# Cross-attention and mixture-of-experts layer on one core: the order in which sixteen SBUF-to-SBUF copies of the keys are issued

## The chip, the cores and the metric

The kernel runs on one core of a Trainium2 chip. The metric is the device time of one execution in microseconds (us), lower is better.

## What is computed

Thirty-two batch elements of 100 tokens of width 128 attend to 1444 context rows each, with 16 heads of width 8, and then go through a layer of eight experts of which each token uses two. Cut to what matters:

```python
def reference(x, ctx, mask, W_q, W_k, W_v, W_o, gate_w, w1, w2):   # x [32,100,128], ctx [32,1444,128]
    n = layernorm(x)
    q, k, v = heads(n @ W_q.T), heads(ctx @ W_k.T), heads(ctx @ W_v.T)      # 16 heads of 8
    a = exp(clip(q @ k.T / sqrt(8), -50, 50)); a = a / a.sum(-1)
    x = x + merge(a @ v) @ W_o.T
    z = layernorm(x)
    p = softmax(z @ gate_w); the two best experts of a token, weights renormalised
    return x + sum(weight * (gelu(z @ w1[e]) @ w2[e]) for the two best e)
```

## The kernel before

The program is written by engine, with semaphores by hand. After a prologue for batch element 0 (a "batch" below), `attend` runs 32 times, once per batch, and then the experts' stage begins.

**A batch on TensorE.** The scores of a batch are 48 matmuls (12 tiles of 128 keys by 4 groups of 4 heads), three to a chunk, so 16 chunks (`score_chunk`, L676). Step c of a batch computes chunk c+1 of the same batch; step 15 computes chunk 0 of the next one. ScalarE takes the exponential of each chunk (L886), VectorE clips it (L1041), and TensorE weighs the values with it (`weigh_values`, L688) some steps later. Between them each step has one piece of preparation for the next batch or of finishing of the batch before, in the order of `STEPS`: turn and project the context for the keys (L600, L605) in steps 0 to 5, finish the attention of the batch before, project queries and values, rank.

**The keys.** The projected keys `k_full` are split on VectorE into `k_hi`, a copy in the type F32R (L944), and the remainder `k_lo` (L946), each 128 partitions by 1536 columns: heads lie along partitions, a group of four heads being one quarter of 32 partitions. The scores matmul wants, for each group g of heads, a stationary operand with 128 rows that holds that group's hi, lo, hi and lo parts one under another. This is `k_stack[p]`, of 128 partitions by 4 groups by 1536 columns, in two buffers p. It is filled by `stack_keys`: sixteen DMAs on SyncE's queue, each of 32 partitions by 6144 bytes, from quarter g of `k_hi` or `k_lo` to quarter t of `k_stack[p][:, g]`. Quarter t takes `k_hi` for even t and `k_lo` for odd t.

**What orders this.** SyncE runs `during(b, p)` once per batch: it waits until the batch before is through its last step, loads the context two batches ahead, writes filler rows to HBM (L397), waits until the last of three `k_split` steps is done (after step 5 or 6 of the batch), and issues the sixteen DMAs for the next batch (`stack_keys(1 - p)`, issued at L406). Each adds 16 to `k_stacked`. TensorE waits for all of them in step 15, ahead of chunk 0 of the next batch:

```python
elif not last_one:
    pe.wait_ge(q_stacked, b + 2)
    pe.wait_ge(k_stacked, KD * (b + 2))      # KD = 16 * 16
    pe.wait_ge(exp_ready, CHUNKS * b + c)
    score_chunk(1 - p, 0)
```

VectorE waits for the same count before it overwrites `k_hi` in the next batch. For the first batch the stack is filled in the prologue, and TensorE waits for it ahead of `score_chunk(0, 0)`.

Of the kernel before, what the change touches and what calls it, by code (L numbers as in the profile page):

```python
# [32 lines left out]
F32 = mybir.dt.float32  # L33
# [15 lines left out]
def xattn_moe(nc, x, ctx, mask, W_q, W_k, W_v, W_o, gate_w, w1, w2, out):  # L49
# [7 lines left out]
    GROUPS = 4  # L57
# [86 lines left out]
    with es:  # L144
        def sb(name, shape, dt=F32):
            return es.enter_context(nc.sbuf_tensor(name, shape, dt))
# [4 lines left out]
        def sem(name):  # L151
            return es.enter_context(nc.semaphore(name))
# [25 lines left out]
        k_hi = sb("k_hi", [P, TILES * P], F32R)  # L178
        k_lo = sb("k_lo", [P, TILES * P], F32R)
        k_stack = [sb(f"k_stack{p}", [P, GROUPS, TILES * P], F32R) for p in range(2)]  # L180
# [113 lines left out]
        k_stacked = sem("k_stacked")  # L294
# [79 lines left out]
        def _(sp):  # L374
# [12 lines left out]
            for h in range(2):  # L387
                part = slice(0, QB) if h == 0 else slice(QB, B)
# [11 lines left out]
            def stack_keys(p):  # L400

                R = HG * DH
                for n in range(4 * GROUPS):
                    t, g = (0, 2, 1, 3)[n % 4], (0, 2, 1, 3)[(n + n // 4) % 4]
                    part = (k_hi, k_lo)[t % 2]
                    sp.dma_start(k_stack[p][t * R:(t + 1) * R, g, :].bitcast(F32),  # L406
                                 part[g * R:(g + 1) * R, :].bitcast(F32)).then_inc(k_stacked, 16)

            sp.wait_ge(cleared, 3)
            sp.wait_ge(k_split, KSTEPS)  # L410
            stack_keys(0)
            sp.wait_ge(fill_step, 2)
            sp.dma_start(expert_rows[E * CAP:E * CAP + P, :], fill[:]).then_inc(spare_rows_filled, 16)
            fill_rows(0)

            def during(b, p):

                if later(b):
                    sp.wait_ge(scores_ready, CHUNKS * b)
                    carry_wait(sp, sp_passed)  # L420
                if not (isinstance(b, int) and b + 2 >= B):
                    sp.wait_ge(scratch_filled, scratch_step(b, 0))
                    load_ctx(b + 2, p)
                fill_rows(b + 1)
                sp.wait_ge(k_split, KSTEPS * (b + 2))
                stack_keys(1 - p)
# [866 lines left out]
```

## Time and profile before

| | us |
|---|---|
| three runs | 1182.84, 1183.20, 1185.88 |
| their median | 1183.2 |
| the profiled execution: its time | 1185.88 |
| the profiled execution: its span | 1183.8 |
| TensorE busy in the span | 1074.1 |
| VectorE, ScalarE, GpSimd busy | 823.5, 750.1, 257.2 |
| hardware DMA queue, share of 16 engines | 49.6% |

The span is what the trace covers; the time of the execution has 2.1 us more around it. The trace numbers below are of that one execution, which is the slowest of the three by 2.7 us.

### The profile page before, as it was taken

To read this page: it belongs to the slowest core of one execution; us is meant where nothing else is said; L and a number is where in the kernel's file an instruction comes from. 1 tells how busy PE (TensorE), PEld (TensorE's weight loads), DVE (VectorE), ACT (ScalarE), POOL (GpSimd) and SP (SyncE) were. 2 spreads that over 40 slices of the span, in tenths; PEclk is the share of its full clock that TensorE was granted. 3 is DMA by queue.
4 is the path that set the end of the run, shared out by engine and by line. 5 is a ranking of instruction groups with operands and counts; after the bars stand their busy time and mean duration, and the time that the engine had idled before them with its cause. 6 is when DMAs were issued, how large, how long until landed. Compare 5 with 4: busy or idle time off the path is not lost.

```text
span 1183.8 us, 31043 instructions
## 1 busy us (share of the span) xinstructions
PE 1074.1 (91%) x10734; PEld 778.5 (66%) x10735; DVE 823.5 (70%) x2083; ACT 750.1 (63%) x959; POOL 257.2 (22%) x325
## 2 busy tenths in 40 slices
PE   4699999999999999999999999999999999689990
PEld 3466666666666666666666666666666666389990
DVE  3667777777777777777777777777777777634443
ACT  2476676677667667776766766766767767434440
POOL 2801111111111111111111111111111111235554
PEclk8799999999999999999999999999999999789995
DMA  5555555555555555555555555555555548022225
GB/s 142 153 131 149 151 150 149 149 149 148 142 143 133 139 146 149 149 149 141 138 140 139 139 138 138 138 138 139 144 149 149 149 124 237 23 59 65 63 56 166
DMA packets 89011, 159.58 MB, mean 135 GB/s; under 512 B 13793, under 2 KB 66021, under 8 KB 88981
## 3 DMA queue, kind: packets, MB, share of 16 engines
q1 hardware_dynamic: 84084, 152.55, 49.6%
q0 software_dynamic: 4896, 6.63, 2.0%
q8 instruction: 18, 0.29, 0.1%
q14 instruction: 13, 0.10, 0.0%
HBM read 36.83 MB, written 22.08 MB: 50 GB/s over the span
## 4 chain that ended last, share of the span: by engine, by line
PE 71%; DVE 12%; ACT 5%; issue 4%; DMA 3%; SPq 2%; ACTq 0%; DVEq 0%; POOL 0%; POOLq 0%
PE o_sum L688 20%; PE scores L676 18%; PE scratch L619 7%; PE scratch L605 7%; PE scratch L600 5%; PE scores L792 4%; PE scores L803 4%; ACT k_full L853 4%; DVE probs L1041 3%; DVE q_stack L964 3%; PE scratch L611 2%; DVE v_both L977 2%; PE scratch L649 2%; DVE q_parts L957 1%; DMA x_all<-in_x_dram 1%
## 5 line engine op out<-in xcount | busy, mean ns | idle before, releaser
L886 ACT ACTIVATE probs<-scores 128x1200 f32<-128x1200 f32 x512 | 589.4, 1180 | 104.8 <-PE scores L676 101.9
L676 PE MATMUL scores<-q_stack,k_stack 128*128 128x400 f32 x1536 | 431.3, 395 | 9.0 <-DMA k_stack<-k_lo 8.5
L1041 DVE TENSOR_SCALAR probs<-probs 128x1200 f32<-128x1200 f32 x512 | 388.4, 785 | 48.2 <-ACT probs L886 46.3
L676 PEld LDWEIGHTS scores<-q_stack,k_stack 128*128 128x128 f32 x1536 | 255.8, 190 | 137.1 <-issue 113.8
L688 PE MATMUL o_sum<-probs,v_both 128*17 128x200 f32 x6144 | 315.6, 335 | 11.9 <-DVE probs L1041 11.8
L688 PEld LDWEIGHTS o_sum<-probs,v_both 128*17 128x17 f32 x6144 | 151.6, 97 | 105.0 <-DVE probs L1041 24.6
L559 POOL DMA_INDIRECT expert_rows<-rows,row_atu x64 | 77.8, 1216 | 417.3 <-DMA expert_rows<-fill 353.9
L619 PE MATMUL scratch<-w_turned,ctxT 128*128 128x128 f32 x768 | 108.8, 285 | 10.9 <-DVE v_both L977 7.3
L619 PEld LDWEIGHTS scratch<-w_turned,ctxT 128*128 128x128 f32 x768 | 95.8, 192 | 32.3 <-DVE v_both L977 17.8
L853 ACT COPY k_full<-scratch 128x512 f32<-128x512 f32 (+1 forms) x93 | 52.1, 560 | 92.3 <-PE scratch L605 92.3
L549 POOL TENSOR_SCALAR rstd<-moments 100x1 f32<-100x1 f32 x32 | 39.0, 1219 | 292.7 <-DVE moments L1079 292.7
L605 PE MATMUL scratch<-ctxT,w_turned 128*128 128x512 f32 x186 | 91.1, 571 | 0.0
L944 DVE CAST k_hi<-k_full 128x512 fp32r<-128x512 f32 (+1 forms) x93 | 38.9, 418 | 58.5 <-ACT k_full L853 48.7
L977 DVE COPY v_both<-scratch 128x512 f32<-128x512 f32 x93 | 64.3, 692 | 20.2 <-PE scratch L619 17.3
L583 POOL DMA_INDIRECT expert_outputs<-ctx_nat,tile_home x57 | 56.8, 997 | 64.5 <-DVE ctx_nat L1243 59.7
L946 DVE TENSOR_TENSOR k_lo<-k_full,k_hi 128x512 fp32r<-128x512 f32 (+1 forms) x93 | 61.4, 661 | 3.2
L803 PE MATMUL scores<-w_sb,k_full 128*128 x456 | 61.7, 279 | 1.2 <-ACT k_full L917 1.2
L792 PE MATMUL scores<-ctxT 128*128 128x128 f32 x456 | 62.3, 281 | 0.0
L917 ACT ACTIVATE k_full<-scores 128x512 f32<-128x512 f32 x57 | 34.1, 598 | 40.1 <-PE scores L792 39.5
L803 PEld LDWEIGHTS scores<-w_sb,k_full 128*128 128x128 f32 x456 | 56.3, 194 | 1.7 <-issue 1.6
L792 PEld LDWEIGHTS scores<-ctxT 128*128 128x128 f32 x456 | 57.1, 197 | 0.3
L849 ACT COPY ctxT<-scratch 128x512 f32<-128x512 f32 (+1 forms) x93 | 52.7, 566 | 3.9 <-PE scratch L600 0.9
(145 smaller groups left out, 861.6 us busy)
## 6 DMA issues: line engine op xcount, KB each, us to landing
k_stack<-k_hi SPq DMA_DIRECT2D x256, 192.0 KB, 3.9
k_stack<-k_lo SPq DMA_DIRECT2D x256, 192.0 KB, 4.0
expert_rows<-fill SPq DMA_DIRECT2D x32, 406.2 KB
xT_and_ctx<-in_ctx_dram SPq DMA_DIRECT2D x16, 704.0 KB
ctx_nat<-in_ctx_dram SPq DMA_DIRECT2D x16, 704.0 KB
v_both<-expert_rows SPq DMA_DIRECT2D x57, 65.0 KB, 1.8
xT_and_ctx<-in_L_ffn_w_dram SPq DMA_DIRECT2D x1, 2048.0 KB
w_sb<-in_L_ffn_w_dram SPq DMA_DIRECT2D x8, 256.0 KB
```

The source lines that it names most:

```text
L559: nc.gpsimd.indirect_dma_start(out=expert_rows[0:E * CAP, :], out_offset=bass.IndirectOffsetOnAxis(ap=row_atu[:, k:k + 1], axis=0), in_=ro ...
L605: return nc.tensor.matmul(into[:, 0:KEYS[k]], w_turned[:, WK, :], ctxT[:, KEY_COLS[k]], start=True, stop=True)
L619: last = nc.tensor.matmul(scratch[:, j * P:(j + 1) * P], ctxT[:, t * P:(t + 1) * P], w_turned[:, WV, :], start=True, stop=True)
L676: last = nc.tensor.matmul(scores[:, c % 2, m, 0:GQ], k_stack[p][:, g, t * P:(t + 1) * P], q_stack[p][:, g, :, :].rearrange("p h q -> p (h ...
L688: last = nc.tensor.matmul(o_sum[32 * g:32 * g + VW, s * PQ:(s + 1) * PQ], v_ones[p][:, t, 2 * g + s, :], probs[:, c % RING, m, s * PQ:(s + ...
L792: last = nc.tensor.matmul(scores[:, n % 2, 0, c * P:(c + 1) * P], w1_tile[:, n % 2, c * P:(c + 1) * P], tileT[:, n % 2, :], start=True, st ...
L803: last = nc.tensor.matmul(scores[:, n % 2, 1, 0:D], hiddenT[:, n % 2, c, :], w2_sb[:, bass.ds(expert, 1), c, :].rearrange("f o d -> f (o d)"),
L853: nc.scalar.copy(k_full[:, k, 0:KEYS[k]], scratch[:, 0:KEYS[k]]).then_inc(scratch_emptied, 1)
L886: nc.scalar.activation(probs[:, c % RING, :, :], scores[:, c % 2, :, 0:GQ], ACT.Exp, scale=SCALE).then_inc(exp_ready, 1)
L946: nc.vector.tensor_tensor(k_lo[:, cols], k_full[:, k, 0:KEYS[k]], k_hi[:, cols].bitcast(F32), ALU.subtract).then_inc(k_split, 1)
L977: nc.vector.tensor_copy(v_ones[p][:, k * KC:(k + 1) * KC, :, 0:2 * DH], scratch[:].rearrange("p (t n d) -> p t n d", t=KC, n=PAIRS)).then_ ...
L1041: nc.vector.tensor_scalar(chunk, chunk, LOW, HIGH, ALU.max, ALU.min).then_inc(probs_ready, 1)
```

## The change

The same sixteen copies, with the same sources, destinations and sizes, are issued in another order. Before, destination quarter t runs 0, 2, 1, 3, 0, 2, 1, 3, ... and the source quarter g changes with every copy too. After, t is the outer loop and g the inner one.

```diff
             def stack_keys(p):
 
                 R = HG * DH
-                for n in range(4 * GROUPS):
-                    t, g = (0, 2, 1, 3)[n % 4], (0, 2, 1, 3)[(n + n // 4) % 4]
-                    part = (k_hi, k_lo)[t % 2]
-                    sp.dma_start(k_stack[p][t * R:(t + 1) * R, g, :].bitcast(F32),
-                                 part[g * R:(g + 1) * R, :].bitcast(F32)).then_inc(k_stacked, 16)
+                for t, part in enumerate((k_hi, k_lo, k_hi, k_lo)):
+                    for g in range(GROUPS):
+                        sp.dma_start(k_stack[p][t * R:(t + 1) * R, g, :].bitcast(F32),
+                                     part[g * R:(g + 1) * R, :].bitcast(F32)).then_inc(k_stacked, 16)
```

The pairs (t, g) in order of issue:

```
before  (0,0) (2,2) (1,1) (3,3) (0,2) (2,1) (1,3) (3,0) (0,1) (2,3) (1,0) (3,2) (0,3) (2,0) (1,2) (3,1)
after   (0,0) (0,1) (0,2) (0,3) (1,0) (1,1) (1,2) (1,3) (2,0) (2,1) (2,2) (2,3) (3,0) (3,1) (3,2) (3,3)
```

## Rows read from the trace of the kernel before

**Rows 1.** The page: TensorE's busy time, and its granted clock in 40 slices (tenths).

```profile
PE 1074.1 (91%) x10734; PEld 778.5 (66%) x10735; DVE 823.5 (70%) x2083; ACT 750.1 (63%) x959; POOL 257.2 (22%) x325
...
PEclk8799999999999999999999999999999999789995
```

**Rows 2.** The page, DMA issues: count, KB each, median us from issue to landing.

```profile
k_stack<-k_hi SPq DMA_DIRECT2D x256, 192.0 KB, 3.9
k_stack<-k_lo SPq DMA_DIRECT2D x256, 192.0 KB, 4.0
```

**Rows 3.** Waits: us in total, times, longest; TensorE's, then SyncE's.

```profile
PE scores L676 <- DMA k_stack<-k_lo: 8.5, 1, 8.5
...
SPq L406 <- DVE k_lo L946: 376.5, 31, 16.7
```

**Rows 4.** The chain that ended last, prologue: start us, us, what.

```profile
35.66 5.27 DMA k_stack<-k_lo
40.94 0.14 issue
41.07 2.34 PE scores L676 x6
```

**Rows 5.** SyncE in order of time, one batch: start, us, issues, count.

```profile
303.18 1.17 SPq L406 DMA_DIRECT2D k_stack<-k_hi  x2
...
312.45 1.52 SPq L406 DMA_DIRECT2D k_stack<-k_lo  x2
...
334.01 1.17 SPq L406 DMA_DIRECT2D k_stack<-k_hi  x2
```

**Rows 6.** Issue and landing: a batch's first copy, last two of three batches.

```profile
L406 SPq DMA_DIRECT2D k_stack<-k_hi x1: 535/535/535, 303.2 to 303.2; - x1
...
DMA to landing us min/median/max: 2.8/2.8/2.8
...
L406 SPq DMA_DIRECT2D k_stack<-k_lo x2: 590/741/892, 312.5 to 313.4; - x2
...
DMA to landing us min/median/max: 4.4/4.6/4.7
...
L406 SPq DMA_DIRECT2D k_stack<-k_lo x2: 592/609/626, 651.6 to 652.3; - x2
...
DMA to landing us min/median/max: 4.7/4.7/4.7
...
L406 SPq DMA_DIRECT2D k_stack<-k_lo x2: 590/591/592, 990.9 to 991.5; - x2
...
DMA to landing us min/median/max: 4.5/4.9/5.2
```

**Rows 7.** TensorE in order of time where these three batches are followed by the next.

```profile
318.03 1.21 PE L688 MATMUL o_sum<-probs,v_both 128*17 128x200 f32 x24
319.17 0.82 PE L676 MATMUL scores<-q_stack,k_stack 128*128 128x400 f32 x3
...
658.05 0.82 PE L676 MATMUL scores<-q_stack,k_stack 128*128 128x400 f32 x3
...
996.80 0.78 PE L676 MATMUL scores<-q_stack,k_stack 128*128 128x400 f32 x3
```

**Rows 8.** Windows while a stack is copied; last columns: clock, DMA share, GB/s.

```profile
304.40:305.35 0.95, 0.95 (x8) 0.81 (x6) 0.69 (x2) 0.53 (x2) 0.00 (x0) 1.00 0.92 188
305.35:306.30 0.95, 0.95 (x22) 0.60 (x25) 0.39 (x2) 0.95 (x2) 0.00 (x0) 1.00 1.02 311
...
308.00:316.00 8.00, 7.52 (x83) 5.54 (x83) 6.34 (x18) 5.64 (x7) 0.91 (x2) 1.00 1.01 251
...
335.20:336.15 0.95, 0.95 (x8) 0.81 (x6) 0.72 (x2) 0.51 (x2) 0.00 (x0) 1.00 1.02 207
```

**Rows 9.** Windows: prologue's wait, and a batch from chunk 0 to the stack.

```profile
32.50:41.00 8.50, 0.07 (x1) 0.00 (x0) 7.48 (x48) 0.59 (x1) 6.42 (x9) 0.50 1.04 255
...
288.40:303.20 14.80, 14.27 (x138) 9.45 (x138) 10.11 (x24) 10.79 (x14) 3.29 (x4) 1.00 0.29 85
```

## The prediction, made before the changed kernel was run

> **What bounds the kernel now.** I read the page first: TensorE is busy 91% of the span at nearly the full clock [rows 1], so outside the ends of the program a microsecond matters only if TensorE stops for it. Then the table of waits. TensorE waits for the key stack exactly once, for 8.5 us, in the prologue; the stack's issues themselves wait in all 31 later batches for VectorE's split of the last keys, which is the normal order of work [rows 3]. So the first stack stands on the path that sets the end, and the other 31 seem hidden. "Not waited for" says nothing of how close they come, so the third view is the order of time at the end of a batch, on SyncE, for the copies, and on TensorE. The last view is the DMA rate in windows while a stack is copied.
>
> In the prologue the chain runs through the last copy's landing, 5.27 us after its issue end at 35.66, then 0.14 us, then the first scores matmul [rows 4]. Here every microsecond of the stack counts whole.
>
> In a steady batch the sixteen copies are issued from 303.18 on, and the last begins its issue at 313.4 and lands 4.4 us later (the smaller of the two figures is the last copy's; the one before has 4.7), at 317.8 [rows 5, 6]. The stack thus takes 14.65 us. TensorE begins chunk 0 of the next batch at 319.17, straight after its weighing matmuls and without a pause [rows 7]. The distance is 1.34 us, of which 0.14 us is the time from a landing to the matmul that it frees [rows 4], so 1.2 us of slack. Another batch: 652.3 + 4.7 = 656.95 against 658.05, so 1.1 us less 0.14, 0.95 us [rows 6, 7]. I take 1.1 us for the thirty steady batches. The last stack has none: 991.5 + 5.2 = 996.7 against 996.80 [rows 6, 7]; in this one the experts' weights are already being loaded behind it.
>
> So the kernel is bound by TensorE with a second loop right beneath: chunk 0, keys projected and split (14.8 us from 288.4 to 303.2), stack (14.65), chunk 0. Its length is 14.8 + 14.65 + 0.14 = 29.6 us against the batch's 30.83 us (334.01 - 303.18) [rows 5, 9].
>
> **The change part by part.** Nothing is added or removed: sixteen issues on SyncE, of 192 KB each, before and after [rows 2]. Two issues take 1.2 to 1.5 us either way, and the last one begins 10.2 us after the first [rows 5, 6]. What can change is how fast sixteen copies drain.
>
> Before, they drain slower than they are issued: from issue to landing it is 2.8 us for the first and 4.4 us for the last [rows 6]. In the middle of the stack the 16 DMA engines are wholly busy (share 1.01) and move 251 GB/s [rows 8]. The first copy alone has 0.95 us in which only its 32 source and 32 destination partitions are touched: in that window the rate is 207 GB/s, with the engines no less busy (1.02), and 188 in the other batch shown, where the window sits a little early [rows 8]. In the next 0.95 us, when copies to another quarter are under way too, the rate is 311 [rows 8]. So one copy by itself is slowed by the partitions that it touches, and it is the mixing of quarters that lifts the rate to 250.
>
> The new order puts four copies in a row onto one destination quarter. What the mixing gave goes, at least on the writing side, and I expect most of the stack at the rate of the single copy. Working: 16 x 192 KB is 3.146 MB. The first copy's 2.8 us is 0.95 us of moving and 1.85 us around it; the stack's 14.65 us less 1.85 is 12.8 us of moving, 246 GB/s. At 207 GB/s it is 15.2 us, 2.4 us more. Against this stands what a change of destination quarter gives: a window like the one at 311 instead of 207 moves 99 KB more in 0.95 us, worth 0.5 us. One such gain per stack makes 1.9 us more, three (t from 0 to 1, to 2, to 3) make 1.0 us more. I take 2.1 us, between none and one, because a switch after four equal copies finds the engines less spread out than before. Lower bound 1.0 us. Upper bound: the rate midway between 188 and 207, which is 15.9 us of moving and 3.1 us more. Not taken in are faster drains, for which see the rivals.
>
> The Trainium skill's page "SBUF — State Buffer", section "Door 1: The DMA port swizzle", says that partitions 0 to 63 reach only 8 of 16 DMA ports and 64 to 127 the other 8, at 27.2 GB/s a port. By it the new order spends its first eight copies writing through one set of 8 ports and the last eight through the other, 218 GB/s at most, where the old one alternated between the sets on both sides. That makes 14.4 us of moving, an estimate from that page: 1.6 us more, and with the formula below 18 us in all. The trace's 207 for a single copy agrees with the limit.
>
> **What lies on the path.** With D the time that a stack grows: the first stack and the last count whole, 2D. In the thirty between, D first uses up 1.1 us of slack, and the rest stops TensorE: 30 x (D - 1.1). Nothing later takes it back, since the next stack starts from keys that TensorE itself projects after chunk 0: TensorE is busy 14.27 of these 14.8 us [rows 9], and the half microsecond that is left is its wait for ScalarE's copies of its own results, which follows it. Were all of that won back, 15 us would go from the sum. Sum: 2 x 2.1 + 30 x 1.0 = 34 us. The other waits behind the copies are far: VectorE overwrites the split keys only in the following batch after its first two steps, and the context load and filler rows issued behind the stack, at 320.5, are for later batches. The DMA engines are at a share of 0.29 over the 14.8 us ahead of a stack [rows 9], so copies that end 2 us later push nothing else off.
>
> Against the profiled execution's own 1185.88 us this is 1220; that run lies 2.7 us over the median of the three, and against the median of 1183.2 it is **1217 us**.
>
> **The rivals.**
> *The order makes no difference that reaches TensorE* (D under 1.15 us, where 2D + 30 (D - 1.1) is 3.5 us): 1183 to 1187 us. For it: three switch gains bring D down to 1.0; the 16 engines are reported wholly busy at 207 and at 251 alike, so the busy share proves no limit by partitions, and the slow first copy could be a start-up effect. Against it: the window after it would then be the normal rate, and it is 311 against 251 in the long run [rows 8]. The skill's same page, section "Can I just issue two DMAs to hit both halves?", reports only 6% gained from copies to both halves, since they serialise. By that rule D would be about 6% of 12.8 us, 0.8 us, and the time 1185; the trace has 251 against 207, 21%, and disagrees.
>
> *It drains worse than the single copy*: four copies in a row that write one quarter, two of them in a row reading from neighbouring quarters, hold each other up. At 188 GB/s moving takes 16.7 us, D is 3.9 us, and the sum 7.8 + 84 = 92 us: 1275. For it: the single copy has nothing queued behind it on its own partitions, so the trace does not show this case. Against it: the first copy reads and writes the same 32 partitions at 207, so reading and writing together add nothing visible.
>
> *It drains faster*: if four copies into one quarter stream better, the floor is the issuing, 10.2 us plus 2.8 us of landing, 13.0 us. The first stack then gains at most 2.7 us (15.7 now) and the last 2.9; the thirty between gain nothing, as TensorE does not wait for them [rows 3]. That is 1178 at best, and it decides only if nearly the whole of it comes.
>
> **How the numbers follow.** The forecast (D from 1.15 to 3.1 us, +4 to +66) has 0.74, the hidden case 0.14, the worse one 0.09, the faster one 0.03. Within 0.3% (3.5 us, about what can be told from no change here) is the hidden case with 0.14; slower is 0.83; faster 0.03. The range goes up to D = 3.1, 1249 us, and down into the hidden case, to 1184, since D is a difference of two rates and 1 us of it is 32 us in the result.
>
> **What would show it.** In the changed profile: a wait of TensorE's scores matmul for `k_stack` about 30 times, of 1 us each, where now there is one; the first of them 10.6 instead of 8.5 us; a batch period of 31.8 instead of 30.8 us; the last copy landing 6.5 us after its issue instead of 4.4; the windows inside a stack near 210 GB/s instead of 251, with a short rise at the middle where t goes from 1 to 2; TensorE's busy time unchanged and the clock still 1.0 between. The prediction is wrong if the rate in the stack stays at 250 (then nothing changes), or if it is right but TensorE makes up the stall inside the batch, or if stops of 1 us bring the granted clock down, as it is at 0.50 in the prologue's 8.5 us wait [rows 9]; that would cost far more than the stall.

## The result and the profile after

The changed kernel takes 1222.1 us (median of four runs, 1219.8 to 1224.1) against 1183.3 us (median of four, 1182.8 to 1185.9): a ratio of 1.032, 95% interval 1.030 to 1.035. It is 39 us slower. The forecast was 34 us. The profiled execution after took 1223.99 us with a span of 1221.9 us; before it was 1185.88 and 1183.8. All differences below are between these two traces, 38.1 us apart.

The page of the changed kernel, TensorE's busy time, its granted clock, the share of the hardware queue, and the copies' median time to landing:

```profile
PE 1079.1 (88%) x10734; PEld 780.2 (64%) x10735; DVE 822.9 (67%) x2083; ACT 750.4 (61%) x959; POOL 256.4 (21%) x325
...
PEclk8799999999999999999999999999999999979995
...
q1 hardware_dynamic: 84084, 152.55, 54.4%
...
k_stack<-k_hi SPq DMA_DIRECT2D x256, 192.0 KB, 4.7
k_stack<-k_lo SPq DMA_DIRECT2D x256, 192.0 KB, 5.5
```

The same packets and the same megabytes keep the DMA engines busy for 54.4% of a longer span instead of 49.6%, and landings take 4.7 and 5.5 us instead of 3.9 and 4.0 [rows 2]. TensorE's work is the same; the 5 us more that it is busy go with three stretches at half the clock, to which we come.

The table of waits after (us in total, times, longest), beside the single wait of 8.5 us before [rows 3]:

```profile
PE scores L675 <- DMA k_stack<-k_lo: 39.4, 29, 10.4
...
PE scores L675 <- issue: 4.8, 3, 2.1
```

Twenty-nine waits instead of one, and three more of the same instruction whose releaser the profile doesn't name (one, at 106.22, is shown further down). One steady batch of the changed kernel: SyncE in order of time, the landing of the last two copies, and TensorE in order of time:

```profile
318.24 2.47 SPq L405 DMA_DIRECT2D k_stack<-k_hi  x4
...
326.55 2.77 SPq L405 DMA_DIRECT2D k_stack<-k_lo  x4
...
350.12 2.48 SPq L405 DMA_DIRECT2D k_stack<-k_hi  x4
```

```profile
L405 SPq DMA_DIRECT2D k_stack<-k_lo x2: 591/592/592, 328.1 to 328.7; - x2
...
DMA to landing us min/median/max: 6.3/6.4/6.5
```

```profile
333.08 1.21 PE L687 MATMUL o_sum<-probs,v_both 128*17 128x200 f32 x24
335.31 0.81 PE L675 MATMUL scores<-q_stack,k_stack 128*128 128x400 f32 x3 [1.02 <-DMA k_stack<-k_lo]
```

The issues take hardly longer: the last begins 10.5 us after the first, where it was 10.2. The last copy lands 6.5 us after its issue instead of 4.4 [rows 6], so the stack takes 17.0 us instead of 14.65. TensorE ends its weighing matmuls and stands still for 1.02 us, where before it went straight on [rows 7]. The next stack begins 31.9 us after this one, where it was 30.83 [rows 5]. Windows inside a stack of the changed kernel, and one from chunk 0 to the stack's first issue (last columns: clock, DMA share, GB/s):

```profile
319.40:320.35 0.95, 0.95 (x7) 0.81 (x7) 0.76 (x2) 0.47 (x2) 0.00 (x0) 1.00 1.00 207
320.35:321.30 0.95, 0.95 (x23) 0.60 (x25) 0.35 (x1) 0.95 (x2) 0.00 (x0) 1.00 1.10 207
...
323.04:331.04 8.00, 7.54 (x84) 5.55 (x82) 6.34 (x18) 5.63 (x7) 0.93 (x2) 1.00 1.05 215
...
303.40:318.20 14.80, 14.24 (x134) 9.42 (x138) 9.67 (x22) 10.72 (x14) 3.04 (x4) 1.00 0.29 85
```

The first copy moves at 207 GB/s as before; what is gone is the 311 in the next window, and eight microseconds in the middle run at 215 instead of 251 [rows 8]. These windows count whole packets where they start: 207 GB/s in 0.95 us is exactly one copy of 192 KB, and 311 is one and a half, so the short ones are coarse. The landings say the same without a window. The changed kernel's first copy lands 2.7 us after its issue,

```profile
L405 SPq DMA_DIRECT2D k_stack<-k_hi x1: 535/535/535, 318.2 to 318.2; - x1
...
DMA to landing us min/median/max: 2.7/2.7/2.7
```

and the last 17.0 us after it, so fifteen copies land 0.95 us apart, 206 GB/s; before, it was fifteen in 11.9 us (14.65 less 2.8), 0.79 us apart, 248 GB/s. The fourth row of the windows answers to the window of the same 14.8 us before [rows 9]: TensorE's 14.24 us busy are the 14.27 of before, so nothing was won back there.

In the prologue, the chain:

```profile
35.74 6.09 DMA k_stack<-k_lo
41.83 0.14 issue
41.96 2.34 PE scores L675 x6
```

TensorE starts 0.9 us later than before [rows 4]. The stack took 1.9 us more (17.6 against 15.7, from its first issue to its last landing), but in this execution it was first issued at 24.2 and not at 25.2 us, since the load of x ahead of it was done earlier.

Where the 38.1 us are, by the start of chunk 0 of a batch in the two traces:

| stretch | before | after | more |
|---|---|---|---|
| to chunk 0 of the first batch | 41.1 | 42.0 | 0.9 |
| five batches | 154.8 | 165.9 | 11.1 |
| the next 26 batches | 800.9 | 829.1 | 28.2 |
| from there to the end | 187.0 | 184.9 | -2.1 |

The 26 batches lose 1.08 us each on average: 25 of them 1.05 us, and the last 2.0 us, as its stack has no slack. In the five before them stops are longer, up to 1.6 us: the stacks there take 17.5 to 17.7 us, where before the same ones took 15.0 to 15.6. Three of these stops are followed by a fall of the granted clock. The 2.1 us at the end are not told from noise: that stretch takes 185.6 to 188.6 us in the traces of the experiments. Waits from 200 to 1010 us, then TensorE in order of time at the first fall, then a window on it:

```profile
PE scores L675 <- DMA k_stack<-k_lo: 25.7, 26, 1.0
```

```profile
106.22 0.78 PE L675 MATMUL scores<-q_stack,k_stack 128*128 128x400 f32 x3 [1.62 <-issue]
...
107.13 1.17 PE L675 MATMUL scores<-q_stack,k_stack 128*128 128x400 f32 x3
...
109.09 2.00 PE L687 MATMUL o_sum<-probs,v_both 128*17 128x200 f32 x24
```

```profile
107.30:110.80 3.50, 3.50 (x31) 2.18 (x30) 2.23 (x9) 2.60 (x3) 1.53 (x1) 0.51 0.65 192
111.00:114.00 3.00, 2.80 (x16) 1.84 (x12) 1.10 (x3) 1.18 (x2) 1.48 (x1) 1.00 0.70 183
```

The clock falls to half (1.2 GHz) a microsecond after the stop of 1.62 us, and comes back 3.4 us later; the 24 weighing matmuls take 2.00 us instead of 1.21. It happens at 107, 141 and 176 us in this execution, and each time the stretch from chunk 0 to the stack's first issue is 16.4 us instead of 14.8, some 5 us in all.

### The profile page after: what moved, and what is told of

It is laid out like the page before. It is cut to its first block, busy times and chain, and to the rows that moved or that the text cites. A ratio compares the mean times of both kernels' runs of the same rounds, so it can differ in the third digit from the quotient of the medians.

```text
span 1221.9 us, 31043 instructions
## 1 busy us (share of the span) xinstructions
PE 1079.1 (88%) x10734; PEld 780.2 (64%) x10735; DVE 822.9 (67%) x2083; ACT 750.4 (61%) x959; POOL 256.4 (21%) x325
## 3 DMA queue, kind: packets, MB, share of 16 engines
q1 hardware_dynamic: 84084, 152.55, 54.4%
## 4 chain that ended last, share of the span: by engine, by line
PE 44%; SPq 25%; DMA 18%; ACT 4%; DVE 4%; issue 4%; POOL 0%; ACTq 0%; POOLq 0%; DVEq 0%
SPq L405 23%; DMA k_stack<-k_lo 16%; PE scores L675 11%; PE o_sum L687 11%; PE scratch L604 6%; PE scratch L599 5%; ACT k_full L852 4%; PE scores L791 4%; PE scores L802 4%; DVE k_lo L945 1%; DMA x_all<-in_x_dram 1%; SPq L464 1%; DVE k_hi L943 1%; PE scratch L618 1%; PE scores L781 1%
## 5 line engine op out<-in xcount | busy, mean ns | idle before, releaser
L687 PEld LDWEIGHTS o_sum<-probs,v_both 128*17 128x17 f32 x6144 | 152.2, 97 | 106.6 <-DVE probs L1040 25.3
L618 PEld LDWEIGHTS scratch<-w_turned,ctxT 128*128 128x128 f32 x768 | 95.9, 192 | 32.2 <-DVE v_both L976 17.7
```

The source lines that it names most:

```text
L618: last = nc.tensor.matmul(scratch[:, j * P:(j + 1) * P], ctxT[:, t * P:(t + 1) * P], w_turned[:, WV, :], start=True, stop=True)
L687: last = nc.tensor.matmul(o_sum[32 * g:32 * g + VW, s * PQ:(s + 1) * PQ], v_ones[p][:, t, 2 * g + s, :], probs[:, c % RING, m, s * PQ:(s + ...
```

## The experiments

Each edit is against the kernel before unless it says otherwise. Ratios are to the kernel before, run beside. "Stack" is the median, over the batches with an even period (5 to 29), of the time from the first issue to the last landing; "period" is the mean distance of chunk 0 from batch to batch there. Each is of one traced execution.

### Which side, and how many in a row

```diff
-                for n in range(4 * GROUPS):
-                    t, g = (0, 2, 1, 3)[n % 4], (0, 2, 1, 3)[(n + n // 4) % 4]
+                for t, g in ORDER:
                     part = (k_hi, k_lo)[t % 2]
```

```
e1  ORDER = ((0, 0), (1, 2), (0, 1), (1, 3), (1, 0), (0, 2), (1, 1), (0, 3),
             (2, 0), (3, 2), (2, 1), (3, 3), (3, 0), (2, 2), (3, 1), (2, 3))
e2  ORDER = e1's with t and g exchanged
e3  ORDER = ((0, 0), (0, 2), (0, 1), (0, 3), (2, 0), (2, 2), (2, 1), (2, 3),
             (1, 0), (1, 2), (1, 1), (1, 3), (3, 0), (3, 2), (3, 1), (3, 3))
e4  ORDER = ((0, 0), (1, 1), (2, 2), (3, 3), (0, 1), (1, 0), (2, 3), (3, 2),
             (0, 2), (1, 3), (2, 0), (3, 1), (0, 3), (1, 2), (2, 1), (3, 0))
e10 ORDER = ((0, 0), (2, 2), (0, 1), (2, 3), (1, 0), (3, 2), (1, 1), (3, 3),
             (0, 2), (2, 0), (0, 3), (2, 1), (1, 2), (3, 0), (1, 3), (3, 1))
```

Expected of e1 (writes stay in one half of the partitions for eight copies, quarters mixed, reads alternate):

> The first eight copies write into partitions 0 to 63 and the last eight into 64 to 127, as in the changed kernel, but the quarter written changes with every copy, and the half that is read changes with every copy too. Theory H (copies in a row into the same half of the partitions share a limited way in): the stack still takes 17.0 us and the kernel 1222 us. Rival Q (it is the same quarter of 32 partitions written four times in a row): the stack takes 14.7 us and the kernel 1183 us. Rival R (it is reads from one half two at a time that cost): also 1183 us.

Expected of e2, its mirror image:

> The mirror image of the run before: the half that is written changes with every copy, the first eight copies all read partitions 0 to 63 and the last eight 64 to 127. If only the writing side is limited: the stack takes 14.7 us, 1183 us. If reading is limited in the same way: 17.0 us and 1222 us.

Expected of e3:

> The changed kernel's nested loops with t and g each in the order 0, 2, 1, 3: four copies in a row into one quarter, then four into the other half; reads change half with every copy. Theory H: three switches of half instead of one, worth some 0.3 us each, so a stack of about 16.4 us and a kernel of about 1202 us (range 1192 to 1215). Rival Q: still four in a row into each quarter, so 17.0 us and 1222 us.

Expected of e4:

> Reads and writes both stay in one half of the partitions for two copies, then change. Theory H: the stack grows by less than the slack of 1.1 us, to about 15.3 us, so that TensorE hardly waits: 1184 to 1188 us. If every pair costs as much as a long run: 17.0 us and 1222 us.

Expected of e10:

> Both sides change half with every copy, as before, but the same quarter is used for two copies out of every four, and there is one place instead of three where a side stays in one half for two copies. If the half is what counts: a stack of 14.5 to 14.8 us, kernel 1183 to 1184 us. If the quarter counted: a longer stack, at 16 us or more and over 1187 us.

| kernel | writes, reads: copies in a row in one half | stack, us | period, us | time, us | ratio (95%) |
|---|---|---|---|---|---|
| before | 1, 1 (or 2, three times) | 14.77 | 30.81 | 1183.3 to 1185.0 | |
| e10 | 1, 1 (or 2, once) | 14.76 | 30.81 | 1183.6 | 0.999 (0.998 to 1.000) |
| e4 | 2, 2 (reads 4, once) | 16.20 | 31.06 | 1195.9 | 1.010 (1.008 to 1.012) |
| e3 | 4, 1 | 16.50 | 31.38 | 1206.8 | 1.020 (1.018 to 1.022) |
| e2 | 1, 8 | 16.61 | 31.48 | 1207.7 | 1.020 (1.018 to 1.022) |
| e1 | 8, 1 | 16.65 | 31.52 | 1212.3 | 1.024 (1.022 to 1.026) |
| after | 8, 2 | 16.99 | 31.86 | 1222.1 | 1.032 (1.030 to 1.035) |

The same eight microseconds of a stack (4.8 to 12.8 us after the first issue) in a window of e1, e2, e3, e4 and e10, in this order:

```profile
316.23:324.23 8.00, 7.54 (x84) 5.55 (x82) 6.34 (x18) 5.64 (x7) 0.93 (x2) 1.00 1.03 211
```

```profile
314.80:322.80 8.00, 7.54 (x84) 5.55 (x83) 6.34 (x18) 5.64 (x7) 0.92 (x2) 1.00 0.98 213
```

```profile
313.15:321.15 8.00, 7.52 (x84) 5.53 (x82) 6.35 (x18) 5.63 (x7) 0.93 (x2) 1.00 1.03 217
```

```profile
313.31:321.31 8.00, 7.54 (x84) 5.55 (x82) 6.34 (x18) 5.63 (x7) 0.93 (x2) 1.00 1.04 230
```

```profile
306.51:314.51 8.00, 7.54 (x84) 5.55 (x82) 6.34 (x18) 5.63 (x7) 0.93 (x2) 1.00 1.03 254
```

The reader should compare the last figure only: all else in these rows is the same work. Three things follow. The half of the partitions counts and not the quarter: e1 changes the quarter that it writes at all but two places and the quarter that it reads with every copy, and gains only 0.34 us of the 2.2, while e10 reuses quarters and drains as the kernel before. Reading is limited as writing is: e2 is e1's mirror image, and its stack and period are within 0.04 us of e1's. (Its time is 4.6 us shorter; in the two traces 3 us of that lie before the first chunk 0 and after the last, and e1's clock falls once at the last batch.) And the gain from changing halves goes with short runs already: runs of two on both sides cost 1.4 of the 2.2 us, runs of four on the writing side alone 1.7. Here the expectation for e4 was wrong (15.3 us of stack and hardly a wait forecast, 16.2 us and 26 waits found), and that for e3 named a stack of 16.4, close to the 16.50, but a time of 1202 against 1206.8 us, within its range. The expected exact equality of e1 with the changed kernel did not hold either: its alternating reads gave back 0.34 us a stack, and e2, for which the same was expected, gave back 0.38.

The Trainium skill's page "SBUF — State Buffer", section "Door 1: The DMA port swizzle", has partitions 0 to 63 and 64 to 127 on 8 ports each, 218 GB/s at most through either. The 211 and 213 of e1 and e2, where one side stays in one half, agree with it, for reads too. Its section "Can I just issue two DMAs to hit both halves?" puts the gain of using both at 6%; 254 against 211 is 20%, so here the measurement decides: copies queued one behind the other do overlap across halves, if both sides change with each copy.

### Is it the landing alone, and how much slack is there

e5 and e6 keep the order of before and put one or three more copies ahead of each stack, counted with it. e9 does the same with one copy in the changed kernel.

```diff
-    KD = 16 * 4 * GROUPS
+    KD = 16 * (4 * GROUPS + EXTRA)
...
+        spare = nc.dram_tensor("spare", [EXTRA, P // GROUPS, TILES * P], F32, kind="Internal").ap()
...
                 R = HG * DH
+                for n in range(EXTRA):
+                    sp.dma_start(spare[n], k_hi[(n * 2 % 3) * R:(n * 2 % 3 + 1) * R, :].bitcast(F32)).then_inc(k_stacked, 16)
```

Expected of e5:

> The order of before, with one more copy of 192 KB (a quarter of the hi keys, to a spare place in HBM) ahead of each stack and counted with it. If the loss comes from the landing of the stack alone, and there is 1.1 us of slack (a batch takes the larger of 30.8 us and the stack's length plus 14.9 us, as the six runs so far show): the stack grows by 0.8 us to 15.6 us, TensorE does not wait in a steady batch, and the kernel takes 1185 to 1187 us. If there were no slack: 32 times 0.8 us, 1209 us.

Expected of e6:

> The order of before, with three more copies of 192 KB ahead of each stack and counted with it. If the landing alone counts: a stack of 17.1 us, a period of 32.0 us and a kernel of 1222 us, as in the changed kernel, although the order is that of before. If it is the order itself that hurts TensorE or its operands: no more than 1188 us.

| kernel | stack, us | period, us | time, us | ratio (95%) |
|---|---|---|---|---|
| e5 | 15.45 | 30.81 | 1185.5 | 1.001 (1.000 to 1.002) |
| e6 | 16.36 | 31.21 | 1200.2 | 1.013 (1.011 to 1.014) |

e5 lengthens each stack by 0.7 us and costs nothing that can be told: the slack takes it. e6 lengthens it by 1.6 us, not by the 2.4 expected: the added copies cost less than the others, which was not followed up. With the order untouched, TensorE now stops:

```profile
PE scores L679 <- DMA k_stack<-k_lo: 19.3, 24, 9.3
```

So the size expected for e6 was wrong and its mechanism right: a stack that is longer by another cause stops TensorE in the same way. Over all kernels in both tables one rule gives the period: the larger of 30.81 us and the stack plus 14.87 us. It gives 31.07, 31.37, 31.48, 31.52 and 31.86 for e4, e3, e2, e1 and the changed kernel, and 31.23 for e6, with 31.06, 31.38, 31.48, 31.52, 31.86 and 31.21 measured. The stack may thus grow to 15.94 us, 1.17 us beyond the 14.77 it takes.

e8 attacks the wait and leaves the slow drain: the changed kernel's nested loops over groups 0 to 2, then the four copies of group 3 with a semaphore of their own. TensorE waits for it ahead of chunk 1, the first that reads that group; VectorE waits for both counts before it overwrites `k_hi`. The order of issue is thereby not quite that of the changed kernel.

```diff
-    KD = 16 * 4 * GROUPS
+    KD, KD3 = 16 * 12, 16 * 4
...
+                for t in range(4):
+                    for g in range(GROUPS - 1):
+                        sp.dma_start(k_stack[p][t * R:(t + 1) * R, g, :].bitcast(F32),
+                                     (k_hi, k_lo)[t % 2][g * R:(g + 1) * R, :].bitcast(F32)).then_inc(k_stacked, 16)
+                for t in range(4):
+                    sp.dma_start(k_stack[p][t * R:(t + 1) * R, 3, :].bitcast(F32),
+                                 (k_hi, k_lo)[t % 2][3 * R:4 * R, :].bitcast(F32)).then_inc(k_stacked_3, 16)
...
                             pe.wait_ge(exp_ready, CHUNKS * b + c)
+                        if c == 0:
+                            pe.wait_ge(k_stacked_3, KD3 * (b + 1))
                         score_chunk(p, c + 1)
```

> The changed kernel's nested loops over the first three groups, then the four copies of the last group under a semaphore of their own, for which TensorE waits ahead of chunk 1 (the first to use that group) instead of chunk 0. The drain stays slow, about 17.0 us, but what needs all sixteen copies comes 0.95 us later. Forecast by the slack: a wait of 0.1 us a batch, 1187 to 1191 us. If the slow drain costs TensorE in another way than by that wait: still about 1220 us.

Measured: 1187.2 us, ratio 1.002 (1.001 to 1.003). The whole stack lands after 16.66 us, 1.9 us later than before, and its period is 30.82 us. The waits of the scores matmul for copies in e8:

```profile
PE scores L679 <- DMA k_stack<-k_lo: 2.7, 4, 1.4
```

Four waits and 2.7 us are left. A slow drain by itself costs almost nothing; the wait ahead of chunk 0 was the loss. Its stack is 0.33 us shorter than the changed kernel's, which is the order's doing: with all sixteen copies waited for ahead of chunk 0, the rule would give 31.53 us. So of the 1.04 us that a period lost, about 0.33 came back by the order and 0.71 by the later wait.

### Does a stop bring the clock down

> The changed kernel with one more copy of 192 KB (to a spare place in HBM) ahead of each stack and counted with it. This copy added 0.7 us to a stack in the order of before, so the stack should be 17.6 us and TensorE stop 1.7 us in each batch. In the changed kernel three stops of 1.6 us were followed by a stretch at half the clock that cost 1.7 us more, and 26 stops of 1.1 us were not. If longer stops do that every time: a period of 34.2 us and some 1290 us. If the clock falls only now and then: a period of 32.5 us and 1240 us.

Measured: 1249.9 us (1245.5 to 1259.9), ratio 1.057 (1.053 to 1.061), a stack of 17.55 us, a period of 32.43 us; the rule gives 32.42. The waits of e9 from 200 to 1020 us:

```profile
PE scores L678 <- DMA k_stack<-k_lo: 38.8, 25, 1.6
```

In this stretch are 25 stops of 1.5 to 1.6 us, and the granted clock stays whole; so stops longer than the changed kernel's 1.0 us do not each bring it down, and the first of the two expectations is refuted. They are a little shorter than the changed kernel's 1.62 to 1.64 us that were followed by a fall, so by themselves they do not say whether the length decides. Other stops answer that. TensorE in order of time and a window behind the stop, for the last batch of the changed kernel and an early one of e2:

```profile
1037.03 0.78 PE L675 MATMUL scores<-q_stack,k_stack 128*128 128x400 f32 x3 [2.07 <-issue]
...
1037.00:1042.00 5.00, 4.97 (x64) 3.62 (x64) 2.83 (x10) 3.57 (x4) 2.06 (x1) 1.00 1.07 366
```

```profile
105.94 0.79 PE L676 MATMUL scores<-q_stack,k_stack 128*128 128x400 f32 x3 [1.80 <-issue]
...
106.00:112.00 6.00, 5.79 (x50) 4.17 (x50) 3.34 (x11) 3.88 (x5) 2.74 (x2) 1.00 0.53 159
```

No fall follows the stop of 2.07 us in the same kernel, nor the one of 1.80 us in e2, nor one of 1.72 us in e9 itself (at 74.56 us). Falls do come with stops of 1.62, 1.63 and 1.64 us in the changed kernel, 1.68 us in e3 and 1.86 us in e1 (both at the last batch), 2.08 us in e6, and 2.15, 2.41 and 2.46 us in e9's early batches, near 145, 108 and 179 us; e9's last stop, 2.85 us, has one too. So the length of the stop alone does not decide it; what does is open. Two of e9's falls last 6.8 us instead of 3.4.

Its runs differ by 14 us, more than those of any other kernel here. The mean granted clock of each run fits falls that vary from run to run: it is 0.965, 0.963, 0.959 and 0.954 for spans of 1243.2, 1245.4, 1250.0 and 1257.7 us, which makes 87, 92, 102 and 116 us at half the clock (one minus the clock, times the span, times two). The slowest has 29 us more of it than the fastest and is 14.5 us longer, the half.

### A version that is faster than both

The first stack stood on the path with 8.5 us before, so its start is worth more than its drain. e11 keeps the order of before and moves the split of the first keys in VectorE's queue ahead of the moments, which wait for the load of x.

```diff
-            moments_of(0)
-            moments_of(1)
             for k in range(KSTEPS):
                 first_keys(k)
+            moments_of(0)
+            moments_of(1)
```

> The kernel before with one edit in the prologue: VectorE splits the first keys before it takes the moments of x, for which it waits 9.9 us for a load. The order of the sixteen copies is that of before. If the first stack stands on the path that sets the end, as the 8.5 us wait says: it is issued 8 us earlier, lands by 36 us instead of 41 us since it then queues behind the loads of x and of the context, and the kernel gains 5 us, 1178 to 1180 us. If something else (the queries, the loads) is due at 41 us anyway: no change.

Measured: 1180.5 us (1179.1 to 1183.2), ratio 0.997 (0.996 to 0.998), just short of 4 us less. The expectation was 5 us, 1178 to 1180. The chain in its prologue:

```profile
34.03 2.08 DVE w_sb L1006 x8
36.11 0.11 DVE mask_f L1028
36.22 0.23 issue
36.45 2.34 PE scores L676 x6
```

Chunk 0 starts 4.6 us earlier. The last copy has landed at 34.7 us, but chunk 0 now waits for VectorE, which has put the mask in place behind eight normalisations, and no longer for a copy.

## Why the prediction was right

The forecast was 1217 us in a range of 1184 to 1249, and it came out at 1222. The mechanism held: a slower drain, a slack that is used up first, then a stop in every batch. By its steps:

- *The first copy's 207 GB/s as the rate of the whole stack.* Right. The changed stack's 17.0 us less the 1.8 us around a copy's moving are 15.2 us, which is 207 GB/s; the landings 0.95 us apart say 206.
- *D = 2.1 us, between none and one gain of 0.5 us from switches.* Measured 2.2 us (16.99 - 14.77). The part of this step that missed is the gain from a switch: 2.2 is nearly the 2.4 us of no gain, and e3's two further switches are worth 0.15 us together against e1. The short rise in the middle that was to be seen can't be told: windows of 1 us there show 197, 258 and 197 GB/s, which is one copy, one and a third and one.
- *Slack of 1.1 us.* Measured 1.17 by the rule of periods.
- *Thirty stops of 1.0 us.* Waits of 1.0 us in each of 26 batches, where a batch lost 1.05 us. The four before them are 1.1 to 1.6 us. The five batches ahead of the steady ones lost 11.1 us, where the sum had 5; 4.8 of it is the clock's.
- *Nothing is won back in the batch.* Right: 14.24 us busy of 14.8 against 14.27.
- *2D for the first and the last stack.* The wait for the first grew from 8.5 to 10.4 us, nearly the 10.6 forecast, but chunk 0 came only 0.9 us later and not 2.1: the load of x was done 1 us earlier. The copies are issued behind that load, so their order is hardly the reason; in the traces that share this prologue the first stack is issued anywhere from 23.1 to 25.3 us. The last stack took 17.95 us against 15.92, as forecast.
- *The clock.* Named among the things that would make the forecast wrong, but without a term in the sum. It cost 4.8 us in the profiled execution, more than the whole miss of 4 us between the two traces.

That the miss is no larger is in part luck. The clock and the longer early stops added 6.1 us to the sum, the steady batches 1.2; the earlier load of x took off 1.2 and the stretch after the batches 2.1. A small slip stands in the first rival: D of 1.15 us makes 3.8 us by the formula, not 3.5.

The hidden case fell because its three switch gains of 0.5 us don't exist. That the slow first copy was only a start-up effect is excluded by e1 and e2, where 211 to 213 GB/s go on through the stack. The worse case, a drain slower than the single copy's, did not show in any order, and neither did the faster one.

The forecast argued from quarters of 32 partitions, with the halves as a side remark. This was the weaker part of its reasoning: the experiments say it is halves, on both sides. For this change the two can't be told apart, since the new order stays in one quarter for four copies and in one half for eight.

## What to carry to other kernels

A transfer that the table of waits never names can still be 1.2 us from the path: subtract landing from the start of its consumer before calling it hidden, and compare the period of the second loop with that of the bound (here 29.6 against 30.8 us). For a queue of copies between 32-partition slices, change the half of the partitions (0 to 63, 64 to 127) with every copy, on the reading and on the writing side; runs of two already lose most of it. If the drain can't be made faster, move the wait to the consumer that really needs the last copy: in e8 that gave back some two thirds of the loss, and with its slightly better order all but 2 of the 39 us.

## What the hardware showed that was not expected

The DMA engines are reported as wholly busy (shares of 0.98 to 1.05) at 211 GB/s and at 254 GB/s alike, so that share says nothing of how well they drain: a row of 6144 bytes counts its engine as busy for 0.48 us at 215 GB/s and for 0.40 us at 254 GB/s (an estimate: the share times 16 engines times the row's bytes, over the rate). Reads from one half of the partitions cost as much as writes into one (16.61 and 16.65 us of stack). And TensorE's clock fell to half for 3.4 or 6.8 us after some stops of 1.62 to 2.85 us between batches, but not after others of 1.72, 1.80 and 2.07 us, nor after any of e9's 25 stops of 1.5 to 1.6 us from 200 to 1020 us.
